# Attention in a graph network on one core: the smaller branch in one three-operand VectorE step, two ScalarE passes per block, heads scaled on ScalarE, head 1's rows through a transfer

## The chip, the cores and the metric

The kernel runs on one core of a Trainium2 chip, in one launch. Time is the device time of the launch in microseconds. Its engines are TensorE (matmuls), VectorE, ScalarE, GpSimd and SyncE (SP, which here only issues transfers); the profile writes them PE, DVE, ACT, POOL and SP.

## The reference

Eight graph layers run over 1250 nodes with 512 features and 20000 edges. The change lies in the last, an attention layer with 4 heads of 128 features:

```python
logits = leaky_relu(a_src . h[src] + a_dst . h[dst], 0.2)      # per head and edge
ex     = exp(logits - segment_max(logits, src)[src])
attn   = ex / segment_sum(ex, src)[src]
out    = x + segment_sum(attn * h[dst], src)                    # heads side by side
```

## The kernel before, in words

The graph is held dense: a matrix of edge counts between all pairs of nodes (`total`, here `sums`), cut into 10 tiles of 125 nodes (P = 125, NT = 10). An attention step i = 10h + k does head h and the tile k of 125 destination nodes, against all 1250 source nodes, as one block of 125 x 1250. There are 40 steps.

The exponent is the logit less the row's maximum. Turned in sign, it is the smaller of two branches, each a row (spread over all partitions) less a number of each partition: `near - dst` and `far - 0.2 dst`, both cut off at zero. `head_rows[h % 2]` holds the two rows of head h, in two buffers for even and odd heads.

Before, ScalarE makes the second branch with a relu (L1246, into `neg_t`) and the first (L1247, into one of three `pos_t` buffers), VectorE takes the smaller of the two (L1696, `smaller`), ScalarE the exponential (L1253), and VectorE multiplies by the counts (L1708, into one of two `attn_t` buffers). TensorE then adds the block times the head's features into PSUM, 10 products of 125 x 129 in two passes each (L1026); column 129 gathers the sum of the row. In heads 2 and 3 the second branch of odd steps is made on VectorE (`vector_neg`, L1691).

VectorE runs `attention`: one step ahead it issues `smaller(i + 1)`, then the multiply of step i. After the second step of the next head, `finish_head` (L1675 to L1681) takes the reciprocals of a head's sums and adds its 10 scaled tiles onto `selfs`; SP then stores them. In steps 0 to 19, after each even one, VectorE also does one of ten reductions for the maxima of head 3 (`tile_top`, L1650), and `finish_tops` ends that after step 19.

The rows of heads 0 and 1 are spread by TensorE (`spread_tops`, L986) and copied by ScalarE (L1214, L1215); those of heads 2 and 3 are transposed (L1009), copied (`copy_top_rows`, L1233), written to DRAM by SP and read back into all partitions (`load_head_rows`, L520 and L524). Semaphores order all this; each engine runs its own list in the order written. The two buffers of `attn_t`, the three of `pos_t` and the two of `head_rows` set how far one engine can run ahead of another.

Of the kernel before, what the change touches and what calls it, by code (L numbers as in the profile page):

```python
# [12 lines left out]
ALU = mybir.AluOpType  # L13
# [4 lines left out]
P = 125  # L18
# [20 lines left out]
SLOPE = 0.2  # L39
# [67 lines left out]
def build(nc, a, out):  # L107
    ctx = ExitStack()
    with ctx:
# [114 lines left out]
        neg_t = [arena[:, WTS_AT:WTS_AT + NODES], arena[:, 7660:7660 + NODES]]  # L224
# [4 lines left out]
        neg_vec = arena[0:P, 47322:47322 + NODES]  # L229
# [7 lines left out]
        minus_dst = small[:, 192:192 + 4 * NT].rearrange("p (t v) -> p t v", v=4)  # L237
# [122 lines left out]
        pos_ready = sem("pos_ready")  # L360
        neg_ready = sem("neg_ready")
        below = sem("below")
        expd = sem("expd")
# [27 lines left out]
        def vector_neg(i):  # L391

            return i >= (HEADS - 2) * NT and i % 2 == 1

        def top_bank(h):

            return 3 if h in (1, 2) else 7
# [33 lines left out]
        def _(sp):  # L431
# [98 lines left out]

            with sp.If(general != 0):
# [152 lines left out]
        def _(pe):  # L684
# [293 lines left out]
            def spread_tops(h):  # L978

                pe.wait_ge(top_ready, h + 1)  # L980
                for v in range(2):
                    pe.wait_ge(adrow_ready, 3 + v)
                    if h:
                        pe.wait_ge(headrow_ready, v + 1)
                    for t in range(NT):
                        last = pe.matmul(ps[:, 5 * (1 - v) + t // 4, (t % 4) * P:(t % 4 + 1) * P], lhsT=score2[0:P, h, v, t:t + 1].broadcast_to([P, 128]),  # L986
                                         rhs=ident[0:P, 0:P], start=True, stop=True)
                    last.then_inc(headrow_mm, 1)
# [7 lines left out]
            for t in range(NT):  # L996
# [5 lines left out]
                if t == 6:  # L1002
                    spread_tops(0)
            spread_tops(1)

            def transpose_tops(h):

                pe.wait_ge(top_ready, h + 1)
                pe.transpose(ps[0:2 * NT, top_bank(h), 256:256 + P], score2[0:P, h].rearrange("p v t -> p (v t)"),  # L1009
# [737 lines left out]
```

## Time and profile before

| | us |
|---|---|
| median of 3 runs | 1664.16 (1663.18 to 1666.76) |
| profiled execution | 1655.82 |
| its span, first to last instruction | 1654.1 |
| TensorE busy | 1492.4 (90%) |
| VectorE busy | 792.5 (48%) |
| ScalarE busy | 410.2 (25%) |
| mean granted TensorE clock | 0.966 |

The busy shares are means over eight layers. The attention loop takes the last tenth of the span, and there VectorE and ScalarE are busy nearly all the time; it has to be read by itself.

### The profile page before, as it was taken

What the parts mean: (1) busy time and instruction counts of PE and PEld (TensorE: products, weight loads), DVE (VectorE), ACT (ScalarE), POOL (GpSimd) and SP (SyncE); (2) the same over time, 40 slices, a digit from 0 to 9 for tenths busy, and PEclk for the clock granted to TensorE, in tenths of its full rate; (3) what the DMA queues carried; (4) which work ended last, traced back from release to release, by engine and by line L of the source; (5) the groups of instructions that cost most, each with busy time, mean ns of one, the idle gap of its engine ahead of it and who ended that gap; (6) DMA issues with size and microseconds to landing.
All of it is one profiled execution on the core that took longest, in us unless ns stands there. A gap on an engine that the chain in (4) does not pass through costs nothing.

```text
span 1654.1 us, 14461 instructions
## 1 busy us (share of the span) xinstructions
PE 1492.4 (90%) x5692; PEld 881.6 (53%) x5692; DVE 792.5 (48%) x1139; ACT 410.2 (25%) x612; POOL 311.4 (19%) x308
## 2 busy tenths in 40 slices
PE   4898999786998999999999999999999999995676
PEld 2334555454774547854444444447547447555665
DVE  6564899793672112432111244222212115578997
ACT  1122333232212112311001100110110113239985
POOL 2488888820000001100100021000000001100000
PEclk9999999998998999999999999999999999898998
DMA  9798443433330004253300043701001012200111
GB/s 226 254 323 251 101 115 85 105 115 95 123 119 13 0 1 123 78 127 68 96 0 0 0 138 93 164 3 56 0 20 39 1 32 78 84 20 0 48 47 32
DMA packets 56806, 135.46 MB, mean 82 GB/s; under 512 B 17832, under 2 KB 29434, under 8 KB 56093
## 3 DMA queue, kind: packets, MB, share of 16 engines
q1 hardware_dynamic: 23654, 74.63, 15.1%
q0 software_dynamic: 18800, 47.76, 11.2%
q10 hardware_dynamic: 14270, 11.94, 2.7%
q8 instruction: 56, 0.92, 0.2%
q14 instruction: 26, 0.21, 0.0%
HBM read 108.05 MB, written 22.92 MB: 79 GB/s over the span
## 4 chain that ended last, share of the span: by engine, by line
PE 65%; POOL 14%; DVE 6%; issue 6%; ACT 4%; DMA 3%; SPq 0%; POOLq 0%; DVEq 0%; ACTq 0%
PE ps L778 31%; POOL edge_table L631 14%; PE ps L842 11%; PE ps L835 10%; PE ps L848 8%; DMA arena<-in_L_gnn_basis 2%; PE ps L772 2%; DVE arena L1708 1%; ACT arena L1246 1%; ACT arena L1247 1%; ACT arena L1253 1%; PE ps L1026 1%; DVE arena L1342 1%; DVE arena L1696 1%; PE ps L974 1%
## 5 line engine op out<-in xcount | busy, mean ns | idle before, releaser
L778 PE MATMUL ps<-arena 128*125 128x512 f32 x1360 | 617.8, 605 | 6.3 <-ACT arena L1106 6.3
L778 PEld LDWEIGHTS ps<-arena 128*125 128x125 f32 x1360 | 251.8, 192 | 293.7 <-issue 286.3
L631 POOL DMA_INDIRECT edge_table<-arena x160 | 229.4, 1433 | 93.3 <-issue 93.3
L842 PE MATMUL ps<-z_rel,wide 125*125 125x512 f32 x800 | 188.5, 398 | 16.2 <-issue 16.2
L842 PEld LDWEIGHTS ps<-z_rel,wide 125*125 125x125 f32 x800 | 149.7, 187 | 55.8 <-issue 18.3
L835 PE MATMUL ps<-arena 125*125 125x512 f32 x400 | 172.0, 592 | 0.0
L1026 PE MATMUL ps<-arena 125*125 125x129 f32 x800 | 107.2, 295 | 51.6 <-DVE arena L1708 48.6
L848 PE MATMUL ps<-z_sage,counts 125*125 125x512 f32 x600 | 144.0, 400 | 4.2 <-issue 4.2
L749 PE MATMUL ps<-arena 128*128 128x512 f32 x240 | 117.4, 635 | 31.3 <-DMA arena<-in_L_gnn_basis 30.9
L1342 DVE SCALAR_TENSOR_TENSOR arena<-arena,att 128x1024 f32<-128x1024 f32 x116 | 142.7, 1278 | 5.9 <-DMA arena<-in_L_gnn_basis 5.6
L1106 ACT ACTIVATE arena<-ps 128x500 f32<-128x500 f32 x80 | 46.3, 586 | 370.3 <-PE ps L772 370.3
L1026 PEld LDWEIGHTS ps<-arena 125*125 125x125 f32 x800 | 100.8, 205 | 58.0 <-DVE arena L1708 43.9
L1556 DVE TENSOR_TENSOR arena<-ps,arena 125x512 f32<-125x512 f32 x40 | 27.6, 690 | 217.0 <-PE ps L835 113.7
L848 PEld LDWEIGHTS ps<-z_sage,counts 125*125 125x125 f32 x600 | 111.5, 187 | 35.8 <-issue 8.1
L835 PEld LDWEIGHTS ps<-arena 125*125 125x125 f32 x400 | 75.0, 188 | 96.6 <-issue 96.6
L749 PEld LDWEIGHTS ps<-arena 128*128 128x128 f32 x240 | 45.1, 199 | 95.2 <-issue 59.9
L1134 ACT ACTIVATE wide<-arena 125x2500 fp32r<-125x2500 uint8 x20 | 45.9, 2294 | 132.3 <-PE ps L842 129.3
L1421 DVE TENSOR_TENSOR z_sage<-ps,z_sage 125x512 fp32r<-125x512 f32 x30 | 20.7, 691 | 113.7 <-ACT z_sage L1123 113.7
L1418 DVE SCALAR_TENSOR_TENSOR z_rel<-ps,gates,z_rel 125x512 fp32r<-125x512 f32 x40 | 29.9, 748 | 93.4 <-ACT z_rel L1121 93.4
L1433 DVE TENSOR_TENSOR arena<-ps,arena 125x512 f32<-125x512 f32 x50 | 34.5, 689 | 82.8 <-PE ps L778 82.8
L1554 DVE SCALAR_TENSOR_TENSOR arena<-ps,inv_deg,arena 125x512 f32<-125x512 f32 x30 | 22.5, 750 | 96.9 <-PE ps L848 96.9
L1430 DVE SCALAR_TENSOR_TENSOR arena<-ps,node_scale,arena 125x512 f32<-125x512 f32 x20 | 15.0, 750 | 108.6 <-PE ps L778 108.6
(190 smaller groups left out, 1369.5 us busy)
## 6 DMA issues: line engine op xcount, KB each, us to landing
arena<-in_L_gnn_basis SPq DMA_DIRECT2D x120, 512.0 KB, 5.2
x_resid<-arena POOLq DMA_DIRECT2D x30, 250.0 KB, 2.7
adj_weight<-arena ACTq DMA_DIRECT2D x50, 122.1 KB
counts<-adj_count POOLq DMA_DIRECT2D x1, 6103.5 KB, 34.6
arena<-adj_weight SPq DMA_DIRECT2D x2, 2929.7 KB
arena<-x_resid POOLq DMA_DIRECT2D x20, 250.0 KB, 3.2
arena<-in_L_gnn_W POOLq DMA_DIRECT2D x4, 1024.0 KB, 6.7
arena<-in_L_gnn_Ws_neigh POOLq DMA_DIRECT2D x3, 1024.0 KB, 6.9
```

Source lines behind the costliest of these rows:

```text
L631: pool.indirect_dma_start(table_d, bass.IndirectOffsetOnAxis(slot[:, c:c + 1], 0), rec[:, c, :], None, bounds_check=last_slot, oob_is_err= ...
L749: last = pe.matmul(ps[:, bank, :], lhsT=diag[:, n // 2 % 4, :], rhs=basis_ring[:, n % 4, 512 * c:512 * (c + 1)], start=(j == 0), stop=(j = ...
L772: last = pe.transpose(ps[:, g % 2, k * P:(k + 1) * P], h_all[0:P, t, k * 128:(k + 1) * 128], ident[0:P, 0:P])
L778: last = pe.matmul(bank, lhsT=hT_tile(g)[:, k, :], rhs=w(k), start=(k == 0), stop=(k == KT - 1))
L835: last = pe.matmul(bank, lhsT=adjacency[:, t, k * P:(k + 1) * P], rhs=zfull[0:P, k, :], start=(k == 0), stop=(k == NT - 1))
L842: last = pe.matmul(bank, lhsT=wide[0:P, g % 2, k, r, :], rhs=z_rel[0:P, k, r, s, :], start=(k == 0 and r == 0 and s == 0), stop=(k == NT - ...
L848: last = pe.matmul(bank, lhsT=counts[0:P, t, k * P:(k + 1) * P], rhs=z_sage[0:P, s, k, :], start=(k == 0 and s == 0), stop=(k == NT - 1 an ...
L1026: last = pe.matmul(ps[0:P, 4 * (h % 2) + t // 3, (t % 3) * (LAT + 1):(t % 3 + 1) * (LAT + 1)], lhsT=attn_t[0:P, (h * NT + k) % 2, t * P:(t ...
L1106: act.activation(hT_tile(g).rearrange("p k c -> p (k c)"), ps[:, g % 2, 0:KT * P], ACT.Copy).then_inc(hT_ready, 1)
L1134: act.activation(wide[0:P, g % 2], typed[0:P, :, :, t * P:(t + 1) * P], ACT.Copy).then_inc(widened, 1)
L1342: last = dve.scalar_tensor_tensor(w, half, coef, w, ALU.mult, ALU.add)
L1433: dve.tensor_tensor(selfs[0:P, t], bank, bias[0:P, l % 2, :], ALU.add).then_inc(zvec_out, 1)
```

## The change

It is one rewriting of a step's arithmetic with what follows from it.

The smaller of `near - dst` and `far - 0.2 dst` is the smaller of `near - 0.8 dst` and `far`, less `0.2 dst`. VectorE makes the inner part in one three-operand step straight from the rows (L1711 of the kernel after, in place of L1696; L1691 is gone). ScalarE has one relu left, with the bias `-0.2 dst` (L1253 after), and the exponential (L1255 after), which now waits for it through the semaphore `above_zero`. VectorE issues `smaller` two steps ahead in place of one and waits there for its own multiply (`attn`), which frees the buffer.

A head's end is split: VectorE takes the reciprocals (`head_shares`), ScalarE scales the ten tiles into `scaled`, two in each of the third to seventh step of the next head (`scale_head`, L1243 after), and VectorE adds all ten at once after the ninth (`add_head`, L1689 after). The last head is finished as before.

Head 1's rows go the way of heads 2 and 3: transposed, copied, and through DRAM. `spread_tops` is left for head 0 alone and comes one product earlier. SP now issues the rows of a head ahead of the store of an earlier one.

```diff
         gat_w = arena[:, T_AT:T_AT + KT * H].rearrange("p (k f) -> p k f", k=KT)
         a_both = arena[:, T_AT + 2048:T_AT + 3072].rearrange("p (v f) -> p v f", v=2)
...
             def load_head_rows(h):
 
-                sp.wait_ge(top_row, h - 1)
+                if h == 1:
+                    for n in range(2):
+                        sp.wait_ge(x_stored[n], 16 * 15)
+                sp.wait_ge(top_row, h)
                 sp.dma_start(rows_d.rearrange("(v h) (t c) -> h v t c", v=2, t=NT)[h], top_rows[:, h % 2, :]).then_inc(rows_stored, 16)
-                sp.wait_ge(rows_stored, 16 * (h - 1))
-                sp.wait_ge(expd, NT * (h - 1))
+                sp.wait_ge(rows_stored, 16 * h)
+                if h >= 2:
+                    sp.wait_ge(below, NT * (h - 1))
                 for v in range(2):
                     sp.dma_start(head_rows[h % 2][v], rows_d[4 * v + h].partition_broadcast(128)).then_inc(headrow_in, 16)
...
+            load_head_rows(1)
...
             with sp.Else():
+                load_head_rows(2)
                 store_head(0)
-                load_head_rows(2)
+                load_head_rows(3)
                 store_head(1)
-                load_head_rows(3)
                 store_head(2)
                 store_head(3)
...
+            def transpose_tops(h):
+
+                pe.wait_ge(top_ready, h + 1)
+                pe.transpose(ps[0:2 * NT, top_bank(h), 256:256 + P], score2[0:P, h].rearrange("p v t -> p (v t)"),
+                             ident[0:P, 0:P]).then_inc(top_transposed, 1)
...
-                if t == 6:
-                    spread_tops(0)
-            spread_tops(1)
...
+                if t == 5:
+                    spread_tops()
+            pe.wait_ge(headrow_ready, 1)
+            transpose_tops(1)
...
             for h in range(HEADS):
-                if h >= 2:
-                    pe.wait_ge(top_row, h - 1)
+                if h:
+                    pe.wait_ge(top_row, h)
...
                     if k == TOP_ROWS_AT and 1 <= h < HEADS - 1:
-                        pe.wait_ge(head_out, h)
+                        pe.wait_ge(end_scaled, h)
                         transpose_tops(h + 1)
...
-                if t == 6:
-                    copy_head_rows(0)
-            for n in range(2):
-                act.wait_ge(x_stored[n], 16 * 15)
-            copy_head_rows(1)
+                if t == 5:
+                    copy_head_rows()
...
-            def below_pos(i):
+            def scale_head(h, t):
+
+                if t == NT - 1:
+                    act.wait_ge(shares_ready, h + 1)
+                    if h:
+                        act.wait_ge(head_out, h)
+                c0 = (t % 3) * (LAT + 1)
+                last = act.activation(scaled[:, t, :], ps[0:P, 4 * (h % 2) + t // 3, c0:c0 + LAT], ACT.Copy, scale=rden[0:P, t:t + 1])
+                if t == NT - 1:
+                    last.then_inc(end_scaled, 1)
+                if t == 0:
+                    last.then_inc(head_scaled, 1)
+
+            copy_top_rows(1)
+            for i in range(HEADS * NT):
                 h, k = divmod(i, NT)
-                if k == 0 and h < 2:
-                    act.wait_ge(headrow_ready, 2 * h + 2)
-                elif k == 0:
-                    act.wait_ge(headrow_in, 32 * (h - 1))
-                if i == 1:
-                    act.wait_ge(top_ready, 3)
-                if i >= 3:
-                    act.wait_ge(attn, i - 2)
-                if not vector_neg(i):
-                    act.activation(neg_t[i % 2][0:P], head_rows[h % 2][1][0:P], ACT.Relu, bias=minus_slope_dst[0:P, k, h:h + 1])
-                act.activation(pos_t[0:P, i % 3], head_rows[h % 2][0][0:P], ACT.Relu, bias=minus_dst[0:P, k, h:h + 1]).then_inc(pos_ready, 1)
-
-            below_pos(0)
-            below_pos(1)
-            for i in range(HEADS * NT):
                 act.wait_ge(below, i + 1)
+                act.activation(pos_t[0:P, i % 3], pos_t[0:P, i % 3], ACT.Relu, bias=minus_slope_dst[0:P, k, h:h + 1]).then_inc(above_zero, 1)
+                act.wait_ge(above_zero, i + 1)
                 act.activation(pos_t[0:P, i % 3], pos_t[0:P, i % 3], ACT.Exp, scale=-1.0).then_inc(expd, 1)
-                if i + 2 < HEADS * NT:
-                    below_pos(i + 2)
-                if i % NT == TOP_ROWS_AT and 1 <= i // NT < HEADS - 1:
-                    copy_top_rows(i // NT + 1)
+                if k == TOP_ROWS_AT + 1 and 1 <= h < HEADS - 1:
+                    copy_top_rows(h + 1)
+                if h and 2 <= k <= 6:
+                    scale_head(h - 1, NT - 1 - 2 * (k - 2))
+                    scale_head(h - 1, NT - 2 - 2 * (k - 2))
...
-            dve.tensor_scalar(minus_dst[0:P], score[0:P, :, 0:4], -1.0, None, ALU.mult)
+            dve.tensor_scalar(minus_rest_dst[0:P], score[0:P, :, 0:4], SLOPE - 1.0, None, ALU.mult)
...
-            def finish_head(h):
+            def head_shares(h):
 
                 dve.wait_ge(attn_used, NT * (h + 1))
+                if h:
+                    dve.wait_ge(head_scaled, h)
...
                 step(dve.reciprocal(rden[0:P], rden[0:P]))
+                dve.engine_nop().then_inc(shares_ready, 1)
+
+            def add_head(h):
+
+                dve.wait_ge(head_scaled, h + 1)
+                x = selfs[0:P, :, h * LAT:(h + 1) * LAT]
+                dve.tensor_tensor(x, scaled, x, ALU.add).then_inc(head_out, 1)
+
+            def finish_head(h):
+
+                head_shares(h)
+                b0 = 4 * (h % 2)
                 for t in range(NT):
                     c0 = (t % 3) * (LAT + 1)
                     x = selfs[0:P, t, h * LAT:(h + 1) * LAT]
@@ -1682,32 +1699,36 @@
                 last.then_inc(head_out, 1)
...
             dve.wait_ge(x3_in, 16)
-            dve.wait_ge(zact_out, z_before(GAT + 1))
+            dve.wait_ge(headrow_ready, 2)
+            dve.wait_ge(zact_mm, z_before(GAT + 1))
 
             def smaller(i):
 
                 h, k = divmod(i, NT)
-                if vector_neg(i):
-                    dve.tensor_scalar(neg_vec, head_rows[h % 2][1][0:P], minus_slope_dst[0:P, k, h:h + 1], 0.0,
-                                      ALU.add, ALU.max).then_inc(neg_ready, 1)
-                    dve.wait_ge(neg_ready, sum(vector_neg(j) for j in range(i + 1)))
-                dve.wait_ge(pos_ready, i + 1)
-                neg = neg_vec if vector_neg(i) else neg_t[i % 2][0:P]
-                dve.tensor_tensor(pos_t[0:P, i % 3], pos_t[0:P, i % 3], neg, ALU.min).then_inc(below, 1)
+                if k == 0 and h:
+                    dve.wait_ge(headrow_in, 32 * h)
+                near, far_rows = (v[0:P] for v in head_rows[h % 2])
+                dve.scalar_tensor_tensor(pos_t[0:P, i % 3], near, minus_rest_dst[0:P, k, h:h + 1], far_rows, ALU.add, ALU.min).then_inc(below, 1)
 
             def attention(count, ready):
 
                 smaller(0)
+                smaller(1)
                 for i in range(HEADS * NT):
-                    if i + 1 < HEADS * NT:
-                        smaller(i + 1)
+                    h, k = divmod(i, NT)
+                    if i + 2 < HEADS * NT:
+                        if i:
+                            dve.wait_ge(attn, i)
+                        smaller(i + 2)
                     dve.wait_ge(expd, i + 1)
                     if i >= 2:
                         dve.wait_ge(attn_used, i - 1)
                     ready(i)
                     dve.tensor_tensor(attn_t[0:P, i % 2], pos_t[0:P, i % 3], count(i), ALU.mult).then_inc(attn, 1)
-                    if i % NT == 1 and i > NT:
-                        finish_head(i // NT - 1)
+                    if h and k == 1:
+                        head_shares(h - 1)
+                    if h and k == 8:
+                        add_head(h - 1)
                     if i < 2 * NT and i % 2 == 0:
                         tile_top(HEADS - 1, i // 2)
                     if i == 2 * NT - 1:
```

On VectorE, at the turn from head 1 to head 2 (the end of one step pair, the finish of the head, the start of the next pair), this stood before:

```order
L1696 TENSOR_TENSOR arena<-arena 125x1250 [waits pos_ready]
L1708 TENSOR_TENSOR arena<-arena 125x1250 [waits attn_used,expd]
L1675 TENSOR_SCALAR arena<-ps 125x9 [waits attn_used]
L1676 TENSOR_SCALAR arena<-ps 125x1 [waits dve_step]
L1677 RECIPROCAL arena<-arena 125x10 [waits dve_step]
L1681 SCALAR_TENSOR_TENSOR arena<-ps,arena 125x128 [waits dve_step]
L1681 SCALAR_TENSOR_TENSOR arena<-ps,arena 125x128 x9
L1691 TENSOR_SCALAR arena<-arena 125x1250
L1696 TENSOR_TENSOR arena<-arena 125x1250 [waits pos_ready,neg_ready]
L1708 TENSOR_TENSOR arena<-arena 125x1250 [waits attn_used,expd]
```

and this now:

```order
L1711 SCALAR_TENSOR_TENSOR arena<-arena 125x1250 [waits attn]
L1727 TENSOR_TENSOR arena<-arena 125x1250 [waits attn_used,expd]
L1680 TENSOR_SCALAR arena<-ps 125x9 [waits head_scaled,attn_used]
L1681 TENSOR_SCALAR arena<-ps 125x1 [waits dve_step]
L1682 RECIPROCAL arena<-arena 125x10 [waits dve_step]
L1683 ISA [waits dve_step]
L1711 SCALAR_TENSOR_TENSOR arena<-arena 125x1250 [waits attn]
L1727 TENSOR_TENSOR arena<-arena 125x1250 [waits attn_used,expd]
```

The ten scaled additions (L1681) and the odd steps' pass (L1691) have left this place, the step that took the smaller branch waits for VectorE's own multiply in place of ScalarE, and a bare signal (L1683) hands the shares to ScalarE.

On ScalarE, in the third step of head 2 and what follows, this stood before:

```order
L1253 ACTIVATE arena<-arena 125x1250 [waits below]
L1246 ACTIVATE arena<-arena 125x1250 [waits attn]
L1247 ACTIVATE arena<-arena 125x1250
L1253 ACTIVATE arena<-arena 125x1250 [waits below]
L1247 ACTIVATE arena<-arena 125x1250 [waits attn]
```

and this now:

```order
L1253 ACTIVATE arena<-arena 125x1250 [waits below]
L1255 ACTIVATE arena<-arena 125x1250 [waits above_zero]
L1243 ACTIVATE arena<-ps,arena 125x128 [waits head_out,shares_ready]
L1243 ACTIVATE arena<-ps,arena 125x128
L1253 ACTIVATE arena<-arena 125x1250 [waits below]
L1255 ACTIVATE arena<-arena 125x1250 [waits above_zero]
L1243 ACTIVATE arena<-ps,arena 125x128 x2
```

ScalarE now waits for VectorE ahead of the relu and for itself ahead of the exponential, no longer for `attn`, and the scalings stand between the exponential of one step and the relu of the next.

## Rows read from the trace of the kernel before

**Rows 1.** the chain of waits, in order of time: start us, length us, what.

```profile
1482.36 4.48 PE ps L986 x40
...
1493.05 1.28 ACT L1253
```

**Rows 2.** the timeline of VectorE, start of the loop: start us, length us; in brackets idle before.

```profile
1490.62 1.46 DVE L1696 TENSOR_TENSOR arena<-arena 125x1250 f32<-125x1250 f32 x1 [9.32 <-ACT arena L1247]
...
1495.62 1.46 DVE L1708 TENSOR_TENSOR arena<-arena 125x1250 f32<-125x1250 f32 x1 [1.10 <-ACT arena L1253]
```

**Rows 3.** the timeline of ScalarE in head 0.

```profile
1509.87 1.32 ACT L1246 ACTIVATE arena<-arena 125x1250 f32<-125x1250 f32 x1
...
1512.32 1.23 ACT L1253 ACTIVATE arena<-arena 125x1250 f32<-125x1250 f32 x1
1513.46 1.32 ACT L1246 ACTIVATE arena<-arena 125x1250 f32<-125x1250 f32 x1
```

**Rows 4.** windows: stretch, us; busy us (instructions) by engine, granted clock, DMA share, GB/s.

```profile
1505.00:1535.00 30.00, 20.97 (x174) 19.44 (x173) 29.39 (x27) 30.00 (x26) 0.00 (x0) 1.00 0.00 1
```

**Rows 5.** the timeline of VectorE in heads 2 and 3.

```profile
1572.94 1.45 DVE L1708 TENSOR_TENSOR arena<-arena 125x1250 f32<-125x1250 f32 x1
...
1602.01 0.87 DVE L1691 TENSOR_SCALAR arena<-arena 125x1250 f32<-125x1250 f32 x1
...
1608.40 0.86 DVE L1691 TENSOR_SCALAR arena<-arena 125x1250 f32<-125x1250 f32 x1
```

**Rows 6.** TensorE in the loop: one row of its timeline, one of the windows.

```profile
1599.40 2.46 PE L1026 MATMUL ps<-arena 125*125 125x129 f32 x20 [1.19 <-DVE arena L1708]
...
1584.10:1588.50 4.40, 4.40 (x20) 4.35 (x21) 4.37 (x4) 1.29 (x1) 0.00 (x0) 0.50 0.04 12
```

**Rows 7.** three-operand steps: two groups of the page by line, and a timeline row.

```profile
L1342 DVE SCALAR_TENSOR_TENSOR arena<-arena,att 128x1024 f32<-128x1024 f32 x116 | 142.7, 1278 | 5.9 <-DMA arena<-in_L_gnn_basis 5.6
...
L1554 DVE SCALAR_TENSOR_TENSOR arena<-ps,inv_deg,arena 125x512 f32<-125x512 f32 x30 | 22.5, 750 | 96.9 <-PE ps L848 96.9
...
326.82 2.48 DVE L1342 SCALAR_TENSOR_TENSOR arena<-arena,att 128x1024 f32<-128x1024 f32 x2
```

**Rows 8.** the timeline of VectorE in head 0.

```profile
1510.23 1.45 DVE L1708 TENSOR_TENSOR arena<-arena 125x1250 f32<-125x1250 f32 x1
1511.60 1.45 DVE L1650 CUSTOM_DVE_ANT_1 max_t<-ad_rows,counts 125x1250 f32<-125x1250 f32 x1
...
1513.10 1.46 DVE L1696 TENSOR_TENSOR arena<-arena 125x1250 f32<-125x1250 f32 x1
```

**Rows 9.** the timeline of VectorE, small operations at the end of head 1.

```profile
1570.29 0.17 DVE L1658 SCALAR_TENSOR_TENSOR top<-top 125x10 f32<-125x10 f32 x1
1570.49 0.18 DVE L1659 TENSOR_TENSOR arena<-top,arena 125x10 f32<-125x10 f32 x1
1570.58 0.16 DVE L1660 SCALAR_TENSOR_TENSOR arena<-arena,top 125x10 f32<-125x10 f32 x1
```

**Rows 10.** head 3's rows: ScalarE's copy, SP's transfers, and L524's time to landing.

```profile
1588.98 0.26 ACT L1233 ACTIVATE arena<-ps 20x125 f32<-20x125 f32 x1 [3.59 <-PE ps L1009]
...
1591.18 0.83 SPq L524 DMA_DIRECT2D arena<-gat_rows  x2
...
DMA to landing us min/median/max: 3.9/4.8/5.5
```

**Rows 11.** ScalarE's groups by line, over the whole span.

```profile
L1121 ACT ACTIVATE z_rel<-ps,gates 125x512 fp32r<-125x512 f32 x40 | 27.5, 687 | 111.8 <-PE ps L778 111.8
```

**Rows 12.** the timeline of VectorE, the end of a head.

```profile
1577.05 0.16 DVE L1675 TENSOR_SCALAR arena<-ps 125x9 f32<-125x9 f32 x1
...
1577.69 2.68 DVE L1681 SCALAR_TENSOR_TENSOR arena<-ps,arena 125x128 f32<-125x128 f32 x10
```

**Rows 13.** the timeline of the end: VectorE, TensorE.

```profile
1639.46 2.85 DVE L1708 TENSOR_TENSOR arena<-arena 125x1250 f32<-125x1250 f32 x2
...
1640.97 4.67 PE L1026 MATMUL ps<-arena 125*125 125x129 f32 x40 [1.18 <-DVE arena L1708]
```

More of the change, by code:

```diff
@@ L223, in build @@
         attn_t = arena[:, 5160:7660].rearrange("p (n c) -> p n c", n=2)
-        neg_t = [arena[:, WTS_AT:WTS_AT + NODES], arena[:, 7660:7660 + NODES]]
+        scaled = arena[0:P, WTS_AT:WTS_AT + NT * LAT].rearrange("p (t f) -> p t f", t=NT)
         pos_t = arena[:, 22740:22740 + 3 * NODES].rearrange("p (n c) -> p n c", n=3)
@@ L236, in build @@
         minus_slope_dst = small[:, 128:128 + 4 * NT].rearrange("p (t v) -> p t v", v=4)
-        minus_dst = small[:, 192:192 + 4 * NT].rearrange("p (t v) -> p t v", v=4)
+        minus_rest_dst = small[:, 192:192 + 4 * NT].rearrange("p (t v) -> p t v", v=4)
         score = small[:, 256:256 + 8 * NT].rearrange("p (t v) -> p t v", v=8)
@@ L359, in build @@
         x3_in = sem("x3_in")
-        pos_ready = sem("pos_ready")
-        neg_ready = sem("neg_ready")
         below = sem("below")
+        above_zero = sem("above_zero")
+        shares_ready = sem("shares_ready")
+        end_scaled = sem("end_scaled")
+        head_scaled = sem("head_scaled")
         expd = sem("expd")
@@ L389, in build @@
         TOP_ROWS_AT = 3
-        def vector_neg(i):
-            return i >= (HEADS - 2) * NT and i % 2 == 1
         def top_bank(h):
-            return 3 if h in (1, 2) else 7
+            return 3 if h == 2 else 7
         block = ctx.enter_context(nc.Block())
@@ L976, in spread_scores, with spread_tops @@
                 last.then_inc(adrow_mm, 1)
-            def spread_tops(h):
-                pe.wait_ge(top_ready, h + 1)
+            def spread_tops():
+                pe.wait_ge(top_ready, 1)
                 for v in range(2):
                     pe.wait_ge(adrow_ready, 3 + v)
-                    if h:
-                        pe.wait_ge(headrow_ready, v + 1)
                     for t in range(NT):
-                        last = pe.matmul(ps[:, 5 * (1 - v) + t // 4, (t % 4) * P:(t % 4 + 1) * P], lhsT=score2[0:P, h, v, t:t + 1].broadcast_to([P, 128]),
+                        last = pe.matmul(ps[:, 5 * (1 - v) + t // 4, (t % 4) * P:(t % 4 + 1) * P], lhsT=score2[0:P, 0, v, t:t + 1].broadcast_to([P, 128]),
                                          rhs=ident[0:P, 0:P], start=True, stop=True)
                     last.then_inc(headrow_mm, 1)
+            def transpose_tops(h):
+                pe.wait_ge(top_ready, h + 1)
+                pe.transpose(ps[0:2 * NT, top_bank(h), 256:256 + P], score2[0:P, h].rearrange("p v t -> p (v t)"),
+                             ident[0:P, 0:P]).then_inc(top_transposed, 1)
             pe.wait_ge(agg_out, agg_before(GAT))
@@ L1023, in _ @@
                     if k == 0 and h >= 2:
-                        pe.wait_ge(head_out, h - 1)
+                        pe.wait_ge(head_scaled, h - 1)
                     for t in range(NT):
@@ L1207, in copy_ad_row, with copy_head_rows @@
                 act.activation(ad_rows[:, h, :], ps[:, 5 * (1 - h % 2):5 * (1 - h % 2) + 3, :].rearrange("p n c -> p (n c)")[:, 0:NODES], ACT.Copy).then_inc(adrow_ready, 1)
-            def copy_head_rows(h):
+            def copy_head_rows():
                 for v in range(2):
-                    act.wait_ge(headrow_mm, 2 * h + v + 1)
+                    act.wait_ge(headrow_mm, v + 1)
                     b0 = 5 * (1 - v)
-                    act.activation(head_rows[h][v][:, 0:8 * P].rearrange("p (n c) -> p n c", n=2), ps[:, b0:b0 + 2, 0:4 * P], ACT.Copy)
-                    act.activation(head_rows[h][v][:, 8 * P:NODES], ps[:, b0 + 2, 0:2 * P], ACT.Copy).then_inc(headrow_ready, 1)
+                    act.activation(head_rows[0][v][:, 0:8 * P].rearrange("p (n c) -> p n c", n=2), ps[:, b0:b0 + 2, 0:4 * P], ACT.Copy)
+                    act.activation(head_rows[0][v][:, 8 * P:NODES], ps[:, b0 + 2, 0:2 * P], ACT.Copy).then_inc(headrow_ready, 1)
             copy_ad_row(0)
```

11 lines of the change are left out of this document (4 added, 7 removed).

## The prediction

> **What bounds the kernel now.** I read the chain of waits first, from the end backwards. Up to 1482.4 us it is TensorE's (the products of the last layer and, last, the spreading of head rows, which ends near 1486.8) [rows 1]; none of that is touched but the spreading. From there to the end the chain runs through ScalarE and VectorE in the attention loop, 40 steps that make one block of 125 x 1250 each. I therefore cut the last 172 us into a start, heads 0 and 1, heads 2 and 3, and a tail, and read each by the timeline of its engine.
>
> At the start VectorE sits idle for 9.3 us until ScalarE has made the two branches of step 0 [rows 2]; the first multiply (call it mult 0, L1708) begins at 1495.62. In heads 0 and 1 a step is three ScalarE passes, 1.23 + 1.22 + 1.14 us from start to start, so 3.59 us from one L1246 to the next [rows 3], and ScalarE is busy for all of 30.00 us in a stretch of 30 [rows 4]. The reader should see at the same place that VectorE has hardly more room: 29.39 of 30.00 us [rows 4], because each second step there also carries a reduction (L1650) for head 3's row maxima. In heads 2 and 3 ten of the twenty L1246 passes are on VectorE already (L1691), and VectorE sets the pace: 6.39 us for two steps, from one L1691 to the next [rows 5]. TensorE needs 2.46 us a step at full clock [rows 6] and waits.
>
> **What a step costs after.** VectorE: one three-operand step (L1696's place, no L1691) and the multiply. The trace has no three-operand step of this size. The nearest is L1342 at 128 x 1024: 1.278 us alone, two in 2.48, so 1.20 from start to start; L1554 at 512 elements takes 0.750, hence (1.278 - 0.750) / 512 = 1.03 ns an element [rows 7]. That gives 1.20 + 226 x 1.03 ns = **1.43 us**. From below it is bounded by the two-operand step, 1.37 from start to start [rows 8], from above by the full length without overlap, 1.28 + 0.23 = 1.51. I take 1.43, the same operation's row; the bounds are 40 x -0.06 = -2.4 and 40 x 0.08 = +3.2 us.
>
> The three-operand step also waits for the multiply just ahead of it on its own engine (semaphore attn). An instruction that waits so for its predecessor starts 0.20 us after it where one that doesn't starts at 0.09 (L1658 to L1659 against L1659 to L1660) [rows 9]: 0.11 us for a drained pipe. A multiply of 1.45 with such a wait behind it costs 1.485 rather than 1.37. So a plain step is 1.485 + 1.43 = **2.92 us**. The Trainium skill, "VectorE: DVE Perf Modes", section "The DRAIN you can't avoid", has it that a semaphore after each operation costs nothing extra. The row differs; by the rule the 24 drained multiplies of the sum below would give 24 x 0.11 = 2.6 us more gain.
>
> ScalarE: one relu with a pointer bias, 1.32 (as L1246), and the exponential, 1.23 [rows 3]. The exponential now waits for the relu. No row shows ScalarE waiting for itself; on VectorE the waiting instruction starts 0.03 us after its predecessor's end (1570.29 + 0.17 to 1570.49) [rows 9], and I take that. Step: 1.32 + 0.03 + 1.14 = 2.49 us. Into it go ten scalings of 125 x 128 a head, two in each of five steps. One lies between 0.26 (L1233, 20 x 125 with constants) [rows 10] and 0.69 (L1121, 512 elements with a pointer scale) [rows 11]; I take 0.26 + 0.09 for the pointer (1.32 - 1.23 [rows 3]) = 0.35, or 0.26 where the next one overlaps it by 0.09 (1.23 of L1253 against 1.14 to its successor). A head is then 24.9 + 2.6 + 0.2 for the row copy = **27.7 us** on ScalarE against ten plain steps and the head's finish on VectorE, 29.2 + 2.0 = **31.2 us**. VectorE is the bound, with about 0.35 us a step in hand.
>
> **The sum, in differences of the profiled execution.**
> *Start.* VectorE no longer needs ScalarE first: it starts when the last product is through, 1482.4 [rows 1], the rows of head 0 having been copied long before. Step 0: 1482.4 + 1.51 = 1483.9; relu to 1485.3; table load 1.28 [rows 1] to 1486.6; exponential to 1487.9. The 4.5 us of spreading for head 1 and its two copies are off this path, and the small transposition and copy that stand in for them lie under VectorE's first step. Mult 0 moves from 1495.62 to 1487.9: **-7.7**.
> *Heads 0 and 1* (mult 0 to mult 20). Before 1572.94 - 1495.62 [rows 2, 5] = 77.3. After, two steps are: multiply 1.37, reduction 1.50 [rows 8], three-operand step 1.43, drained multiply 1.485, three-operand step 1.43 = 7.22. Ten of these are 72.2; the maxima's end adds 0.57 (four short operations, 0.2 + 0.2 + 0.09 + 0.08, as in [rows 9]), the shares 0.65 (1577.05 to 1577.69 [rows 12]), adding the head 1.40 (1.37 for 30 more elements): 74.8. **-2.5**. The point to see: 7.22 is no better than two ScalarE steps before (7.18). Here the gain is only the stall at the head's end.
> *Heads 2 and 3* (mult 20 to mult 39). Mult 39 is the second of two in one row, so it starts at 1639.46 + 1.37 = 1640.83 [rows 13]. Before 1640.83 - 1572.94 [rows 5] = 67.9. After: 17 three-operand steps 24.3, 14 drained multiplies 20.8, five others at 1.37 (6.9), two shares 1.3, two additions of a head 2.8: 56.1. A head's finish on VectorE was the shares and ten scaled additions, 0.64 + 2.68 [rows 12]; it is 2.05 now. ScalarE waits for the shares in the third step of a head and has to catch up; by my step times it is in time until step 38, the last for which VectorE has no three-operand step to do meanwhile: 0.65 late. 56.8. **-11.1**.
> *Tail.* Before, TensorE does two steps after mult 39 starts: 1640.97 + 4.67 [rows 13] is 4.8 after 1640.83. After, the addition of head 2 stands between mult 38 and mult 39, so only one is left: 1.45 + 0.05 + 2.4 = 3.9. **-0.9**. The last head is finished and stored as before.
> Together **-22.2 us**: span 1654.1 to 1631.9, profiled time 1655.8 to 1633.6. The median of the runs, 1664.16, is 0.5% above the profiled execution, by an amount that no row explains; the difference is carried over to it: **1642.0**.
>
> *Costed at nothing:* the transfer of head rows. Before, from the copy's end (1588.98 + 0.26) to the second landing is 1.9 + 0.4 + 4.8 = 7.1 us [rows 10]. Head 1's rows are copied at about 1483.2 and first read near 1517. Tightest is head 3's: copied in the fifth step of head 2, read by the step that VectorE issues 11 us later. 3.9 us are left; were the transfer twice as long, head 3 would start 3.2 late. The order of SP's queue (rows of head 2 ahead of the store of head 0) costs nothing, since their waits come in that order.
>
> **The rivals.**
> *ScalarE binds after all.* Its wait for itself is the unknown: at least 0.03, at most the fixed part of a pass, 0.26 (the whole of L1233, which is short [rows 10]). At 0.26 a head is 30.0 on ScalarE, still under 31.2, but the steps with scalings become 3.24 against 2.92 and the catching up fails by some 0.7 us a head in heads 2 and 3 and by 1 at the end: +2.4, **1644.5**. The Trainium skill, "ScalarE: Activation LUTs", section "Rules for kernel authors", speaks for this rival: it wants relu and multiplication on VectorE, not on ScalarE. Pass for pass the rows agree (0.87 for L1691 [rows 5], 1.32 for L1246), but the sum above goes by what each engine has to do in all, 27.7 against 31.2.
> *VectorE's wait for itself is free:* each multiply costs 1.37, whether the next step waits for it or not, -2.6, **1639.4**. The spacing of L1658 to L1660 [rows 9] speaks against it. It is the case that the Trainium skill's rule on the drain, named above, would give.
> *Slower: TensorE stays at its low clock.* After a pause its step takes 4.4 us and more at a granted clock of 0.50 (1.2 GHz), against 2.46 at the full 2.4 GHz [rows 6]. Were all 40 steps like that (4.4), TensorE's part would last 176 us from mult 0's new end, 1489.4, to 1665, 20 us later than the 1645.64 of before [rows 13]: **1684**. It decides once the mean step passes (1645.6 - 1489.4) / 40 = 3.9 us, that is (3.9 - 2.46) / (4.4 - 2.46) = 74% of steps at the low clock. Against it: the clock reads 1.00 with TensorE busy 20.97 of 30 us [rows 4], and its pauses get shorter.
> *No gain to speak of* would need all of the start and of heads 2 and 3 to be lost: a three-operand step of 1.43 + 0.55. L1342 excludes it.
>
> **How the numbers follow.** Forecast (VectorE sets the pace) 0.82, ScalarE binding 0.08, free waits 0.04, late rows 0.02 (about 1645), low clock 0.02, no gain 0.02. The forecast's bounds are -2.4 to +3.2 on the step; the level between profile and median is open by 8.3 downwards, since later runs may lie where the profiled one does. So 1633 to 1650. A measurement of this kernel tells about 0.2% from no change. Faster 0.95, same 0.02, slower 0.03.
>
> **What would show it.** Right: VectorE's first block step at about 1482.4 and mult 0 near 1488; two steps in 7.2 us in heads 0 and 1 and 5.84 in heads 2 and 3, VectorE without gaps; a 1.51 us three-operand step; 0.03 between relu and exponential; TensorE at 1.00 in heads 2 and 3. Wrong: VectorE idle behind ScalarE's exponentials, a step of 1.6 or more, or a wait for head rows at the start of head 3.

## The result, and the profile after

| | before | after |
|---|---|---|
| median, us | 1665.46 (1663.18 to 1667.7, 4 runs) | 1640.14 (1637.02 to 1642.02, 4 runs) |
| profiled execution, us | 1655.82 | 1640.54 |
| its span, us | 1654.1 | 1638.7 |
| span up to the end of the last product, "the lead" | 1482.4 | 1489.2 |
| from there to the end, "the loop" | 171.7 | 149.5 |

The ratio is 0.9848, with an interval from 0.983 to 0.9866. The forecast of 1642.0 was a ratio of 0.9867, just above its upper edge. The two rows below the span say why the two profiles alone would mislead: they differ by 15.4 us, but the loop became 22.2 us shorter while the lead, whose work is almost the same, happened to be 6.8 us longer. What the lead does is taken up at the first experiment.

The chain of waits of the kernel after, at the start of the loop (start us, length us, what), answers to [rows 1, 2]:

```profile
1475.44 13.75 PE ps L780 x32
...
1489.42 1.53 DVE arena L1711
1490.95 0.02 issue
1490.97 1.34 ACT arena L1253
1492.31 0.02 issue
1492.33 1.28 ACT L1255
1493.61 0.01 issue
1493.62 1.25 ACT arena L1255
1494.88 0.02 issue
1494.90 1.46 DVE arena L1727
```

VectorE follows the last product at once, and mult 0 comes 5.7 us after that product's end (1489.2), where it came 13.3 us after it before. Each link is one pass or the table load (1.28), with 0.02 at most to hand over; only VectorE's first step comes 0.23 after the last product.

The windows of the kernel after (stretch, busy us of each engine and instructions, granted clock, DMA share, GB/s), heads 0 and 1, then heads 2 and 3:

```profile
1505.00:1535.00 30.00, 20.70 (x171) 19.10 (x169) 29.71 (x25) 20.68 (x16) 0.00 (x0) 1.00 0.00 1
1569.00:1623.00 54.00, 44.58 (x353) 41.26 (x352) 53.28 (x43) 47.47 (x55) 0.00 (x0) 0.97 0.11 37
```

ScalarE, which was busy for 30.00 of 30 [rows 4], now has a third of its time free in heads 0 and 1. VectorE is full in both stretches. Its timeline (start us, length us, in brackets the idle time before) shows the two rhythms, and the end:

```profile
1502.14 1.45 DVE L1727 TENSOR_TENSOR arena<-arena 125x1250 f32<-125x1250 f32 x1
1503.51 1.45 DVE L1653 CUSTOM_DVE_ANT_1 max_t<-ad_rows,counts 125x1250 f32<-125x1250 f32 x1
...
1505.00 1.52 DVE L1711 SCALAR_TENSOR_TENSOR arena<-arena 125x1250 f32<-125x1250 f32 x1
1506.44 1.45 DVE L1727 TENSOR_TENSOR arena<-arena 125x1250 f32<-125x1250 f32 x1
1507.93 1.52 DVE L1711 SCALAR_TENSOR_TENSOR arena<-arena 125x1250 f32<-125x1250 f32 x1
1509.37 1.45 DVE L1727 TENSOR_TENSOR arena<-arena 125x1250 f32<-125x1250 f32 x1
...
1578.92 1.46 DVE L1727 TENSOR_TENSOR arena<-arena 125x1250 f32<-125x1250 f32 x1
1580.42 1.52 DVE L1711 SCALAR_TENSOR_TENSOR arena<-arena 125x1250 f32<-125x1250 f32 x1
1581.85 1.45 DVE L1727 TENSOR_TENSOR arena<-arena 125x1250 f32<-125x1250 f32 x1
...
1623.42 1.46 DVE L1727 TENSOR_TENSOR arena<-arena 125x1250 f32<-125x1250 f32 x1 [0.26 <-ACT arena L1255]
1624.80 1.48 DVE L1689 TENSOR_TENSOR arena<-arena 125x1280 f32<-125x1280 f32 x1
1626.20 1.45 DVE L1727 TENSOR_TENSOR arena<-arena 125x1250 f32<-125x1250 f32 x1
1630.21 0.17 DVE L1680 TENSOR_SCALAR arena<-ps 125x9 f32<-125x9 f32 x1 [2.56 <-PE ps L1027]
```

Two steps take 7.23 us in heads 0 and 1 (1502.14 to 1509.37) and a plain step 2.93 (1578.92 to 1581.85). The three-operand step lasts 1.52 and gives way to the multiply after 1.43 or 1.44. The multiply gives way after 1.37 to an instruction that doesn't wait for it, and after 1.49 or 1.50 to one that does. VectorE waits for ScalarE once after the start, for 0.26 us.

ScalarE's timeline in the steps that carry two scalings each:

```profile
1577.64 0.61 ACT L1243 ACTIVATE arena<-ps,arena 125x128 f32<-125x128 f32 x2
1578.14 1.33 ACT L1253 ACTIVATE arena<-arena 125x1250 f32<-125x1250 f32 x1
1579.51 1.25 ACT L1255 ACTIVATE arena<-arena 125x1250 f32<-125x1250 f32 x1
```

A pair of scalings takes 0.50 of its time (1577.64 to 1578.14), the exponential starts 0.04 after the relu's end, and such a step is 3.0 us: 0.1 longer than VectorE's. That is how ScalarE falls behind a little at a time.

### The profile page after: what moved, and what is told of

It reads as the page before. It is cut to its first block, busy times and chain, and to the rows that moved or that the text cites. A ratio compares the mean times of both kernels' runs of the same rounds, so it can differ in the third digit from the quotient of the medians.

```text
span 1638.7 us, 14347 instructions
## 1 busy us (share of the span) xinstructions
PE 1482.7 (90%) x5653; PEld 872.5 (53%) x5653; DVE 782.7 (48%) x1102; ACT 382.3 (23%) x609; POOL 312.7 (19%) x308
## 3 DMA queue, kind: packets, MB, share of 16 engines
q0 software_dynamic: 18800, 47.76, 11.3%
## 4 chain that ended last, share of the span: by engine, by line
PE 66%; POOL 14%; issue 8%; DVE 7%; DMA 4%; ACT 0%; SPq 0%; DVEq 0%; POOLq 0%; ACTq 0%
PE ps L780 31%; POOL edge_table L633 13%; PE ps L844 12%; PE ps L837 10%; PE ps L850 8%; DVE arena L1727 3%; DMA arena<-in_L_gnn_basis 2%; PE ps L774 2%; DMA edge_table<-arena 1%; DVE arena L1345 1%; PE ps L976 1%; PE ps L934 1%; DVE arena L1711 0%; PE ps L751 0%; PE ps L1027 0%
## 5 line engine op out<-in xcount | busy, mean ns | idle before, releaser
L751 PE MATMUL ps<-arena 128*128 128x512 f32 x240 | 114.1, 622 | 32.8 <-DMA arena<-in_L_gnn_basis 32.2
L1027 PE MATMUL ps<-arena 125*125 125x129 f32 x800 | 101.2, 285 | 39.4 <-DVE arena L1727 38.9
L837 PEld LDWEIGHTS ps<-arena 125*125 125x125 f32 x400 | 75.2, 188 | 96.5 <-issue 96.5
L1027 PEld LDWEIGHTS ps<-arena 125*125 125x125 f32 x800 | 94.4, 194 | 46.9 <-DVE arena L1727 37.7
```

The costliest lines, as they stand in the source:

```text
L751: last = pe.matmul(ps[:, bank, :], lhsT=diag[:, n // 2 % 4, :], rhs=basis_ring[:, n % 4, 512 * c:512 * (c + 1)], start=(j == 0), stop=(j = ...
L837: last = pe.matmul(bank, lhsT=adjacency[:, t, k * P:(k + 1) * P], rhs=zfull[0:P, k, :], start=(k == 0), stop=(k == NT - 1))
L1027: last = pe.matmul(ps[0:P, 4 * (h % 2) + t // 3, (t % 3) * (LAT + 1):(t % 3 + 1) * (LAT + 1)], lhsT=attn_t[0:P, (h * NT + k) % 2, t * P:(t ...
```

## The experiments

"Start", "heads 0 and 1", "heads 2 and 3" and "tail" are the pieces of the loop as the prediction cut it, at mult 0, mult 20 and mult 39. All come from the profiles.

| | lead | loop | start | heads 0, 1 | heads 2, 3 | tail |
|---|---|---|---|---|---|---|
| before | 1482.4 | 171.7 | 13.3 | 77.3 | 67.9 | 13.2 |
| before_again | 1494.0 | 170.7 | 13.3 | 76.4 | 67.9 | 13.2 |
| after | 1489.2 | 149.5 | 5.7 | 74.7 | 56.6 | 12.5 |
| after_again | 1489.7 | 149.6 | 5.7 | 74.7 | 56.6 | 12.5 |
| finish_on_vector | 1489.8 | 155.2 | 5.7 | 75.9 | 60.7 | 12.9 |
| spread_head1 | 1487.9 | 153.3 | 9.6 | 74.7 | 56.6 | 12.4 |
| arithmetic_only | 1493.4 | 158.8 | 9.6 | 75.9 | 60.6 | 12.7 |
| four_buffers | 1485.6 | 147.4 | 5.7 | 73.7 | 55.5 | 12.5 |
| one_ahead | 1496.7 | 149.7 | 5.7 | 73.7 | 57.7 | 12.5 |
| short_maxima_before | 1495.9 | 168.5 | 13.3 | 74.8 | 67.3 | 13.2 |
| short_maxima_after | 1489.7 | 137.8 | 5.7 | 63.0 | 56.6 | 12.6 |
| early_maxima | 1492.4 | 146.8 | 6.6 | 71.1 | 56.6 | 12.6 |
| better | 1492.7 | 143.7 | 6.2 | 69.5 | 55.6 | 12.6 |
| better_again | 1488.1 | 143.7 | 6.4 | 69.2 | 55.5 | 12.6 |

**Both kernels unchanged.** The theory: the loop repeats and the lead moves by chance. The rival: the change itself makes the lead longer.

> The kernel before, unchanged, for a second profile of it. I measure two pieces: the lead (start of the span to the end of the last product L778 ahead of the attention loop; 1482.4 us in the first profile) and the loop (from there to the end of the span; 1654.1 - 1482.4 = 171.7 us). Theory (the change acts in the loop alone; the lead differs by chance from execution to execution): the loop is 171.7 again to 0.5, the lead lies between 1482 and 1492, ratio 1.000. Rival (the first profile is typical and the changed kernel's lead of 1489.4 is 7 us longer because of the change): lead 1482 to 1484.

> The changed kernel, unchanged, for a second profile. Theory: loop 149.3 us again to 0.5, lead anywhere between 1482 and 1492, ratio 0.985 to 0.987. Rival (the change lengthens the lead): lead 1489 or more while the kernel before shows 1482 to 1484.

The loops came back to within 1.0 and 0.1 us; the 1.0 lies in heads 0 and 1 of the kernel before and missed the 0.5 that was expected. The lead of the kernel before went from 1482.4 to 1494.0, past that of the kernel after. Over the study the three leads of kernels with the lead of before (the third is short_maxima_before) have a mean of 1490.7, the eleven others 1490.4. Three leads that spread over 13 us can't exclude a difference of a few us; the timed runs narrow it down. Over all runs of the two unchanged kernels on record (64 and 8) the means are 1662.0 and 1640.2 us, 21.8 apart to some 2 us either way, which is the loop's 22.2 and leaves the lead as it was. The timed ratios of these two were 1.0002 (0.9985 to 1.0018) and 0.9864 (0.9834 to 0.9893). The windows from the last layer's aggregation to the last product, of the kernel before in its first profile:

```profile
1420.70:1482.40 61.70, 58.54 (x190) 29.53 (x189) 49.98 (x82) 16.48 (x23) 2.72 (x3) 0.92 0.15 49
```

and in its second:

```profile
1426.90:1494.00 67.10, 63.74 (x190) 32.07 (x189) 49.68 (x82) 16.48 (x23) 2.72 (x3) 0.85 0.13 45
```

It is the same work, with as much of it on VectorE and ScalarE. TensorE's granted clock was 0.92 in the one and 0.85 in the other, and 5.4 of the 11.6 us arose here; the other 6.2 lie ahead of 1420.7. Over the fourteen profiles the time that the traces show at 1.2 GHz within the lead goes from 75 us in the shortest lead to 113 in the longest, and the two go together (correlation 0.89).

**A head finished on VectorE again**, as one scaled addition a tile, the scalings off ScalarE (what waited for the scalings waits for the addition again):

```diff
-                if h and 2 <= k <= 6:
-                    scale_head(h - 1, NT - 1 - 2 * (k - 2))
-                    scale_head(h - 1, NT - 2 - 2 * (k - 2))
...
-                        head_shares(h - 1)
-                    if h and k == 8:
-                        add_head(h - 1)
+                        finish_head(h - 1)
```

> The changed kernel with one part undone: a head is finished on VectorE (ten scaled additions after the second step of the next head), nothing on ScalarE. Theory (VectorE sets the pace): three heads cost 3.24 instead of 2.05 us on VectorE, +3.6, and after the last multiply TensorE has two steps to do instead of one, +0.9, less 0.3 that VectorE no longer waits near the end: loop 153.5 us. Rival (ScalarE sets the pace in heads 2 and 3): it is relieved of 2.6 us a head, loop 149 or less.

The loop took 155.2 us (ratio 0.9904, 0.9876 to 0.9931), so ScalarE was not what bound: it lost work and the loop became longer. But it became 5.7 us longer, where the theory has 3.6 + 0.9 - 0.3 = 4.2. TensorE's timeline in this kernel:

```profile
1581.86 4.12 PE L1027 MATMUL ps<-arena 125*125 125x129 f32 x20 [3.57 <-DVE arena L1722]
...
1614.24 11.92 PE L1027 MATMUL ps<-arena 125*125 125x129 f32 x80 [3.57 <-DVE arena L1722]
1626.63 2.46 PE L1027 MATMUL ps<-arena 125*125 125x129 f32 x20 [0.47 <-DVE arena L1722]
1629.56 6.87 PE L1027 MATMUL ps<-arena 125*125 125x129 f32 x60 [0.46 <-DVE arena L1722]
```

its windows right behind the second pause of 3.57:

```profile
1614.00:1618.60 4.60, 4.36 (x20) 4.36 (x21) 4.53 (x4) 4.02 (x4) 0.00 (x0) 0.50 0.27 76
```

and VectorE's timeline there:

```profile
1619.01 1.46 DVE L1722 TENSOR_TENSOR arena<-arena 125x1250 f32<-125x1250 f32 x1 [0.34 <-PE ps L1027]
...
1622.18 1.46 DVE L1722 TENSOR_TENSOR arena<-arena 125x1250 f32<-125x1250 f32 x1 [0.15 <-issue]
...
1628.05 2.83 DVE L1722 TENSOR_TENSOR arena<-arena 125x1250 f32<-125x1250 f32 x2
1632.13 1.46 DVE L1722 TENSOR_TENSOR arena<-arena 125x1250 f32<-125x1250 f32 x1 [1.26 <-PE ps L1027]
```

While VectorE finishes the head, TensorE has nothing to do for 3.57 us. It comes back at 0.50 (1.2 GHz), a step takes over 4 us, and VectorE, with two `attn_t` buffers, waits for it: 0.34 + 0.15 = 0.49 us (for the 0.15 the profile names no releaser; by its place it is the same wait).

The 1.26 ahead of the last multiply is something else. By then TensorE is waiting for VectorE again (0.47 and 0.46) and does a step in 2.46. No three-operand step is left, so the multiplies of steps 37 and 38 follow each other directly (1628.05, two in 2.83), and that of step 39 has to wait until TensorE is through with step 37, whose buffer it takes. In the kernel after, the addition of head 2 stands in that place. The two waits, less 0.5 in the tail (0.4 longer, not 0.9), are most of the 1.5 us that the theory lacked.

In the kernel after, VectorE keeps only the shares where this one finishes a head. TensorE's timeline there:

```profile
1577.51 2.46 PE L1027 MATMUL ps<-arena 125*125 125x129 f32 x20 [0.99 <-DVE arena L1727]
```

The pause is 0.99 and the next step runs at full clock (2.46 us).

**Head 1's rows spread on TensorE again**, with no transfer for them:

```diff
-                    spread_tops()
-            pe.wait_ge(headrow_ready, 1)
-            transpose_tops(1)
+                    spread_tops(0)
+            spread_tops(1)
...
+            copy_head_rows(1)
...
-            copy_top_rows(1)
```

> The changed kernel with one part undone: head 1's rows are spread by TensorE (40 products, 4.46 us) and copied by ScalarE ahead of the loop, as before. Theory (the start of the loop is a chain through ScalarE: copy, relu, table load, exponential, first multiply): ScalarE is free 5.9 instead of 1.5 us after the last product, so the first multiply starts 9.8 instead of 5.5 us after it, +4.3: loop 153.6 us. Rival (the copies are hidden, since VectorE needs neither of them for the first head): loop 149.3.

The loop took 153.3 us, with mult 0 at 9.6 (ratio 0.9894, 0.9869 to 0.9919). VectorE's timeline shows its own part done early and the wait behind it:

```profile
1488.12 4.38 DVE L1709 SCALAR_TENSOR_TENSOR arena<-arena 125x1250 f32<-125x1250 f32 x3 [3.50 <-PE ps L775]
1497.45 1.46 DVE L1725 TENSOR_TENSOR arena<-arena 125x1250 f32<-125x1250 f32 x1 [4.96 <-ACT arena L1251]
```

ScalarE can't begin with step 0's relu until it has copied head 1's rows out of PSUM. So the transfer is worth 3.8 us, all of it at the start.

**Both of these undone**, so that only the new arithmetic of a step is left (with the earlier spreading of head 0's rows and SP's new order):

> One part of the change alone on the kernel before: the smaller branch in one three-operand step, two ScalarE passes, two steps ahead; heads finished on VectorE and head 1's rows spread by TensorE, as before. Theory (the parts add up, all on VectorE or on the chain of the start): 149.3 + 4.2 + 4.3 = 157.8 us of loop, so the arithmetic alone is worth 14 of 22. Rival (the arithmetic is worth little until a head's end leaves VectorE): 165 or more.

158.8 us (ratio 0.9939, 0.9918 to 0.9961), against 149.5 + 5.7 + 3.8 = 159.0: the parts add up. Of the 22.2 us, some 13 are the step's arithmetic (3.7 at the start, 1.4 in heads 0 and 1, 7.3 in heads 2 and 3, 0.5 in the tail), 5.7 the scalings on ScalarE and 3.8 the transfer.

**A fourth `pos_t` buffer**, so that the three-operand step waits for the multiply before the last:

```diff
-        pos_t = arena[:, 22740:22740 + 3 * NODES].rearrange("p (n c) -> p n c", n=3)
+        pos_t = [arena[:, at:at + NODES] for at in (22740, 23990, 25240, 7660)]
...
-                        if i:
-                            dve.wait_ge(attn, i)
+                        if i >= 2:
+                            dve.wait_ge(attn, i - 1)
```

> The changed kernel with a fourth pos_t buffer, so that the three-operand step waits for the multiply before last and no longer for the one just issued. Theory (a wait for the instruction just ahead on VectorE costs 0.11 us, 24 times, between the first and the last multiply): loop 146.7 us, two steps in heads 2 and 3 in 5.62 instead of 5.86 us. Rival (such a wait costs nothing): loop 149.3. Second rival (ScalarE, 0.35 us a step in hand, becomes the bound once VectorE is faster): 148 to 149, with VectorE waiting for exponentials in the sixth to ninth step of heads 2 and 3.

147.4 us, 2.1 less. VectorE's timeline, heads 2 and 3:

```profile
1576.86 1.45 DVE L1727 TENSOR_TENSOR arena<-arena 125x1250 f32<-125x1250 f32 x1
1578.23 1.51 DVE L1711 SCALAR_TENSOR_TENSOR arena<-arena 125x1250 f32<-125x1250 f32 x1
1579.66 1.45 DVE L1727 TENSOR_TENSOR arena<-arena 125x1250 f32<-125x1250 f32 x1
...
1617.68 1.46 DVE L1727 TENSOR_TENSOR arena<-arena 125x1250 f32<-125x1250 f32 x1 [0.89 <-ACT arena L1255]
```

The three-operand step now starts 1.37 behind the multiply, 0.12 or 0.13 sooner, and a plain step is 2.80. Part is given back at step 38, where ScalarE is 0.89 us late and not 0.26. The Trainium skill, "VectorE: DVE Perf Modes", "The DRAIN you can't avoid", says that a semaphore after each operation costs nothing extra. The rows here differ: the signal stands behind each multiply in both kernels, and the wait for it by the next instruction cost 0.12.

**One step ahead** in place of two:

```diff
-                smaller(1)
...
-                    if i + 2 < HEADS * NT:
-                        if i:
-                            dve.wait_ge(attn, i)
-                        smaller(i + 2)
+                    if i + 1 < HEADS * NT:
+                        if i >= 2:
+                            dve.wait_ge(attn, i - 1)
+                        smaller(i + 1)
```

> The changed kernel with the three-operand step issued one step ahead instead of two; with three buffers it then waits for the multiply before last. Theory (the exponential of a step is ready 1.52 + 2.68 = 4.20 us after its three-operand step starts, VectorE's multiply is due at 1.43 + 1.37 + 1.43 = 4.23): just in time, the 24 drained waits go, loop 147 to 148. Rival (the lead of two is needed to cover ScalarE): VectorE waits for ScalarE in most steps, 0.2 to 0.5 us each, loop 153 or more.

149.7 us: neither the theory nor the rival. Heads 0 and 1 became 1.0 us shorter, since no instruction waits for its predecessor, and heads 2 and 3 1.1 us longer. VectorE's timeline in a head's third to seventh step:

```profile
1591.31 1.46 DVE L1726 TENSOR_TENSOR arena<-arena 125x1250 f32<-125x1250 f32 x1 [0.26 <-ACT arena L1255]
1592.68 1.52 DVE L1711 SCALAR_TENSOR_TENSOR arena<-arena 125x1250 f32<-125x1250 f32 x1
1594.32 1.46 DVE L1726 TENSOR_TENSOR arena<-arena 125x1250 f32<-125x1250 f32 x1
```

These steps are 3.01 us, ScalarE's length with two scalings, and not 2.80. The second step of lead holds the slack that carries ScalarE through them. Against four_buffers, which has that lead and no such waits either, heads 2 and 3 are 2.2 longer and every other piece is equal: the lead pays there and nowhere else.

**Head 3's maxima made short** (`TILES(3)` is 1 of 10 tiles), in the kernel after and in the kernel before:

```diff
+            def TILES(h):
+
+                return 1 if h == HEADS - 1 else NT
+
...
-                step(dve.tensor_tensor_reduce(max_t[:, :, :], ad_rows[0:P, h, :].rearrange("p (k c) -> p k c", k=NT), counts[0:P, :, t * P:(t + 1) * P].bitcast(F32),
+                step(dve.tensor_tensor_reduce(max_t[:, 0:TILES(h), :], ad_rows[0:P, h, :].rearrange("p (k c) -> p k c", k=NT)[:, 0:TILES(h), :], counts[0:P, 0:TILES(h), t * P:(t + 1) * P].bitcast(F32),
```

> The changed kernel with the ten reductions for head 3's maxima in steps 0 to 18 cut to 125 of 1250 columns (head 3's maxima leave out nine tenths of the nodes). Theory (VectorE alone bounds heads 0 and 1 after the change): each reduction shrinks from 1.50 to about 0.33 us, loop 137 to 138. Rival (ScalarE or TensorE holds heads 0 and 1 at 3.6 us a step): loop 148 or more.

> The kernel before with the same ten reductions cut to 125 of 1250 columns (head 3's maxima leave out nine tenths of the nodes). Theory (before, ScalarE's three passes hold heads 0 and 1 at 3.59 us a step, and VectorE's reductions lie beside them): loop 170 to 172 us, as uncut. Rival (VectorE bounds them before too): 159 to 160.

After: 137.8 us, and the 11.7 us are all in heads 0 and 1 (74.7 to 63.0), so VectorE binds there. Before: 168.5, a little under the 170 to 172 expected, with 1.6 to 2.5 us less in heads 0 and 1, where ten reductions became shorter by about the same 1.17 us each. The windows of that kernel in heads 0 and 1:

```profile
1518.00:1548.00 30.00, 21.04 (x174) 19.50 (x173) 24.13 (x28) 30.00 (x26) 0.00 (x0) 1.00 0.00 1
```

ScalarE stays at 30.00 of 30 and VectorE is idle a fifth of the time: ScalarE set the pace before, but for these 1.6 to 2.5 us, and a change that had relieved VectorE alone would have been worth little there.

**Three reductions ahead of the loop**, in the time in which VectorE waits for the last product (4.06 us in the kernel after):

```diff
+            for t in range(3):
+                tile_top(HEADS - 1, t)
...
-                    if i < 2 * NT and i % 2 == 0:
+                    if 6 <= i < 2 * NT and i % 2 == 0:
```

> The changed kernel with three of the ten reductions for head 3's maxima moved ahead of the loop, into the 3.6 to 4.1 us in which VectorE waits for the last product. Theory (VectorE's work alone sets the loop from its first step on): 4.5 us leave the loop, it starts 0.5 to 0.9 later: loop 145.5 to 146 us. Rival (another engine holds the first steps): 149 or more.

146.8 us. The start is 0.9 longer, because the three don't quite fit into the wait. Heads 0 and 1 are 3.6 shorter and not 4.5: three multiplies now have a waiting step right behind them, 0.12 each, and the multiply of step 2 comes late:

```profile
1505.31 1.46 DVE L1729 TENSOR_TENSOR arena<-arena 125x1250 f32<-125x1250 f32 x1 [0.41 <-PE ps L1027]
```

Here TensorE holds VectorE up. Its granted clock reads 0.50 from 1500.5 to 1505.3.

**With the fourth buffer as well:**

> Both: the fourth buffer (loop 147.4 us alone) and the three early reductions. Theory (both take VectorE's own time, so they add): loop 143.5 us, ratio to the kernel before 0.983. Rival (ScalarE, with less in hand, takes back part): 145 to 146.

> The kernel with the fourth buffer and the three early reductions once more, for more timed runs. Theory (its loop is 5.8 us shorter than that of the changed kernel, 143.7 against 149.5): ratio to the kernel before near 0.983, the lead of any length between 1482 and 1497 us. Rival (what the loop loses comes back in the lead): ratio 0.986 again, the lead once more above 1491.

The loop took 143.7 us both times, 5.8 less than after. The timed ratios are 0.986 (0.9829 to 0.9891) and 0.9843 (0.9818 to 0.9867). They beat before plainly; against 0.9848 and 0.9864 of the kernel after the intervals overlap, so that a faster total is not shown, only a shorter loop.

## Why the prediction was right

**Start.** -7.7 forecast, -7.55 came (13.26 to 5.71). Between the last product's end and VectorE's first step lie 0.23 us of issue that the sum had not. Without the transfer, 3.9 of it would be missing (spread_head1).

**Heads 0 and 1.** -2.5 forecast, -2.6 came (-1.7 against before_again, whose heads 0 and 1 took 76.4); the two steps took 7.23 for 7.22. That the pace would scarcely change although ScalarE was relieved of a third of its time was the point to see, and the two runs with short maxima show it from both sides: ScalarE's limit before and VectorE's after lie close together.

**Heads 2 and 3.** -11.1 forecast, -11.3 came. A plain step took 2.93 for 2.92; the three-operand step 1.52 alone and 1.43 back to back, for 1.51 and 1.43, taken by length from a line of another size [rows 7]. Two small terms were off against each other: the wait for VectorE itself cost 0.12 or 0.13 and not 0.11, and ScalarE came 0.26 late at step 38 and not 0.65. How it came to 0.65 the prediction does not show. By its own step times ScalarE needs 2.6 + 6 x 2.49 + 0.09 = 17.6 us from the shares to the end of step 38's exponential, and VectorE 5 x 2.92 + 1.43 + 1.37 = 17.4 to its multiply: some 0.2 late, about as it came. A pair of scalings cost 0.50 for the 0.52 in that 2.6.

**Tail.** -0.9 forecast, -0.7 came. That the pieces add up to the forecast's 22.2 to the tenth is partly luck: four of them were off by 0.1 to 0.2, and the signs cancel.

**Level.** The difference was carried from a profile to a median 8.3 us above it, with no row for that. The leads explain it: the first profile of before had the shortest lead of all fourteen, 1482.4 against a mean of 1490.5. The profile of after had an ordinary one, and its time, 1640.54, is about the median. The loop's pieces give -22.2; the medians differ by 25.3, with an interval of 22.3 to 28.3, and in the second measurement the interval takes in 22.2. No part of the loop holds the 3 us, and with leads that spread over 14 us by chance they are within what few runs can differ; over all runs on record the means differ by 21.8.

**The rivals.** ScalarE doesn't bind: taking its scalings away made the loop 5.7 us longer. The Trainium skill's rule for it ("ScalarE: Activation LUTs", "Rules for kernel authors": multiplication on VectorE) does not pay here: the scalings on VectorE are these 5.7 us, since VectorE is the full engine. The wait for itself is not free (four_buffers). Rows were not late: the waits of VectorE in the kernel after hold nothing about a transfer. That view (engine, line, waited for: us in total, times, longest):

```profile
DVE arena L1711 <- PE ps L780: 4.1, 1, 4.1
DVE arena L1680 <- PE ps L1027: 2.6, 1, 2.6
DVE arena L1727 <- ACT arena L1255: 1.4, 2, 1.1
```

The low clock did not come to stay, and the granted clock rose from 0.90 to 0.98 in heads 2 and 3, if not to the 1.00 that was to show it. The prediction let this rival rest on pauses getting shorter; finish_on_vector and early_maxima show that it was a real one, at some 0.5 us and not 40.

## What to carry to other kernels

Where two engines are both nearly full in a stage, relieving one of them is worth only the distance to the other: work out what each has to do in a whole period, then look which stalls (a start, a head's end) fall away as well. A lead of one more step has a price where it makes an instruction wait for its predecessor; one more buffer buys the lead without that. Cut the profile at the stage that changes and compare the pieces, since a stage that nobody touched can move the total by half of the gain.

## What the runs showed of the hardware

The lead varied from 1482.4 to 1496.7 us over fourteen executions with practically the same work in it, and it was the longer the more of it TensorE spent at 1.2 GHz (75 to 113 us); the granted clock is 0.92 and 0.85 in the two stretches shown. What sets that clock from one execution to the next stays open.

A pause of TensorE can cost more than its length: after 3.57 us the step behind it took 4.12 us in place of 2.46. After pauses of 0.47 and 0.99 it took 2.46. The length of the last pause alone doesn't decide it. At the end of head 1, this is TensorE in the kernel after, then in one_ahead:

```profile
1567.74 8.77 PE L1027 MATMUL ps<-arena 125*125 125x129 f32 x60 [3.24 <-DVE arena L1727]
...
1574.24 2.46 PE L1027 MATMUL ps<-arena 125*125 125x129 f32 x20 [3.24 <-DVE arena L1726]
```

After the same 3.24 us the one shows a low clock (0.63 over the next 4 us) and the other a step at full speed.
